# Two-layer gated cross-attention on eight cores: another order of the first loads and key products, and another place for two FFN clips

**Trace summary.** One profiled execution on the slowest core, in us unless ns is written; L12 is line 12 of the kernel. 1 busy time (PEld: TensorE's weight loads), 2 busy tenths in 40 slices (PEclk: granted clock), 3 DMA queues, 4 the chain that ended last, 5 costly groups with the idle time before them and its releaser, 6 DMA issues.

```text
span 379.4 us, 5155 instructions; the slowest of 8 cores (376.9 to 379.4 us)
## 1 busy us (share of the span) xinstructions
PE 367.3 (97%) x1861; PEld 302.6 (80%) x1861; DVE 298.3 (79%) x450; ACT 249.9 (66%) x425; POOL 67.8 (18%) x50
## 2 busy tenths in 40 slices
PE   7899999999999999999999999999988999999995
PEld 6687777887778787878787878988967997887774
DVE  1658647649877798989898989796799979889785
ACT  2626523254684889798898795962573888898941
POOL 1003114000301010101181435831711000000000
PEclk9899999999999999999999999999999999999999
DMA  7992723367951995989997667875910995956001
GB/s 176 282 340 80 250 82 105 111 229 182 308 172 18 335 292 175 279 221 315 268 318 190 228 159 244 218 202 171 287 40 0 232 294 182 220 184 212 0 1 50
DMA packets 23082, 72.57 MB, mean 191 GB/s; under 512 B 2640, under 2 KB 4000, under 8 KB 23056
## 3 DMA queue, kind: packets, MB, share of 16 engines
q1 hardware_dynamic: 23056, 72.24, 63.8%
HBM read 71.77 MB, written 0.46 MB: 190 GB/s over the span
## 4 chain that ended last, share of the span: by engine, by line
PE 76%; DVE 10%; ACT 8%; DMA 2%; issue 1%; POOL 1%; SPq 0%; DVEq 0%; ACTq 0%
PE bank L675 16%; PE bank L676 16%; PE bank L677 16%; PE bank L855 5%; PE bank L686 4%; PE bank L682 4%; PE bank L683 4%; PE bank L875 3%; PE bank L872 2%; DVE w_lo L1121 2%; PE bank L873 2%; ACT probs L1068 2%; DMA c_raw<-ctxT 2%; ACT probs L1072 2%; DVE wf_lo_values L1139 1%
## 5 line engine op out<-in xcount | busy, mean ns | idle before, releaser
L1121 DVE TENSOR_TENSOR w_lo<-w_raw,w_hi 128x1024 fp32r<-128x1024 f32 (+3 forms) x128 | 140.0, 1128 | 22.0 <-ACT w_hi L1018 17.6
L1018 ACT ACTIVATE w_hi<-w_raw 128x1024 fp32r<-128x1024 f32 (+3 forms) x127 | 121.3, 989 | 27.6 <-DMA w_raw<-wq 9.7
L675 PE MATMUL bank<-w_hi,xT 128*112 128x512 f32 (+1 forms) x148 | 55.7, 376 | 0.0
L677 PE MATMUL bank<-w_hi,xT 128*112 128x512 f32 (+1 forms) x148 | 55.6, 376 | 0.0
L676 PE MATMUL bank<-w_lo,xT 128*112 128x512 f32 (+1 forms) x144 | 54.0, 375 | 0.0
L675 PE MATMUL bank<-w_hi,cT 128*125 128x512 f32 (+1 forms) x120 | 47.4, 395 | 2.7 <-DVE w_lo L1121 2.7
L676 PE MATMUL bank<-w_lo,cT 128*125 128x512 f32 (+1 forms) x120 | 46.7, 389 | 0.0
L677 PE MATMUL bank<-w_hi,cT 128*125 128x512 f32 (+1 forms) x120 | 46.5, 388 | 0.0
L1068 ACT ACTIVATE probs<-bank,nmax 112x487 f32<-112x487 f32 x48 | 31.4, 667 | 5.3 <-DVE nmax L1272 5.0
L665 POOL TENSOR_SCALAR probs<-probs,rinv 112x487 f32<-112x487 f32 x12 | 8.3, 689 | 129.5 <-DVE rinv L1277 129.5
L677 PEld LDWEIGHTS bank<-w_hi,xT 128*112 128x112 f32 x148 | 25.8, 174 | 5.8
(11 more groups left out here) (173 smaller groups left out, 690.2 us busy)
## 6 DMA issues: line engine op xcount, KB each, us to landing
w_raw<-wo SPq DMA_DIRECT2D x44, 512.0 KB, 6.9
w_raw<-wq SPq DMA_DIRECT2D x32, 512.0 KB, 7.0
w_raw<-wq SPq DMA_DIRECT2D x16, 384.0 KB, 6.9
w_raw<-wv SPq DMA_DIRECT2D x8, 512.0 KB, 5.9
w_raw<-wf SPq DMA_DIRECT2D x8, 512.0 KB, 5.9
w_raw<-wk SPq DMA_DIRECT2D x7, 512.0 KB, 11.6
w_raw<-wv SPq DMA_DIRECT2D x8, 384.0 KB, 4.7
wf_raw_values<-wf SPq DMA_DIRECT2D x5, 512.0 KB, 6.4
```

The lines of the kernel that those rows point to most:

```text
L675: pe.matmul(out, stat[0], mov[0], start=start, stop=False)
L677: return pe.matmul(out, stat[1], mov[0], start=False, stop=stop)
L1018: act.activation(high_of(slab)[:, begun:], raw_of(slab)[:, begun:], ACT.Copy).then_inc(w_high, 1)
L1121: return dve.tensor_tensor(out, raw, f32(high), ALU.subtract)
```

**Timings so far.**

| What | Value |
|---|---|
| median of 3 runs | 381.16 us (380.4 to 421.0) |
| the profiled execution | 381.31 us |
| its span, slowest core (5) | 379.4 us (cores: 376.9 to 379.4) |
| TensorE busy | 367.3 us, 97% |
| VectorE, ScalarE, GpSimd busy | 79%, 66%, 18% |
| mean granted clock of the cores | 0.996 to 1.000 |
| chain that ended last | TensorE 76%, VectorE 10%, ScalarE 8%, DMA 2% |

**Computes.**

```python
x = x + tanh(g_xattn[0]) * attention0(layernorm(x), ctx)   # 32 heads, 8 key heads of 128, rms norm on q and k
x = x + tanh(g_ffn[0])   * ffn0(layernorm(x))              # both operands scaled and clipped to +-448, then x @ w
x = x + tanh(g_xattn[1]) * attention1(layernorm(x), ctx)   # 16 heads, 4 key heads of 96
x = x + tanh(g_ffn[1])   * experts(layernorm(x))           # low-rank experts, mixed by a softmax
# attention: kv = concat(ctx, x); k = kv @ Wk; v = kv @ Wv; softmax(q k^T * scale) v @ Wo
```

**Patch.** The first two context tiles are issued from ScalarE's queue, and SyncE's queue begins with the first halves of the slabs (0, 0) and (1, 0). A new step `KF` multiplies the first context tile with both of these, high by high first, then the second tile with the second halves. The remaining key slabs follow in the order (0, 1), (1, 1), (0, 2), (0, 3), (1, 2), (1, 3). The clips of the FFN tiles 5 and 6 stand before the layer norm of the FFN, and GpSimd no longer waits for the normed x before them. There are ten warm-up matmuls in place of twelve, the last products are cut into 512, 384 and 128 columns, and the tables of split places are new.

```diff
-WARM = 12
+WARM = 10
-UP_COLS = (slice(0, 384), slice(384, 768), slice(768, HID))
+UP_COLS = (slice(0, 512), slice(512, 896), slice(896, HID))
...
-    put("FIRST", 0)
-    put("CH", 0)
-    put("CH", 1)
+    for m in range(2):
+        put("FIRST", m)
+        put("CH", m)
...
+    for m in range(2):
+        multiply(("wk0", m, 0), "KF", m)
+    multiply(("wk0", 0, 1), "KV", "k", 0, 1)
+    multiply(("wk0", 1, 1), "KV", "k", 1, 1)
+    multiply(("wk0", 0, 2), "KV", "k", 0, 2)
+    turn_x(0)
+    multiply(("wk0", 0, 3), "KV", "k", 0, 3)
...
+    put("WP", 5)
+    put("WP", 6)
     put("LN", 1)
     put("XN", 1)
-    for k in range(5, KS - 1):
-        put("WP", k)
...
 CLIPS_AT = (
-    412,
+    399,
 )
...
-            sp.dma_start(raw_of(ring[0])[:, 0:BANK], source(ring[0])[:, 0:BANK]).then_inc(first_loaded, 16)
-            load_context(0)
-            sp.dma_start(raw_of(ring[0])[:, BANK:SLAB], source(ring[0])[:, BANK:SLAB]).then_inc(loaded[0], 16)
-            load_context(1)
-            for i in range(1, PAIRS):
-                load(i)
-                load_context(2 * i)
-                load_context(2 * i + 1)
+            for m in range(2):
+                sp.dma_start(raw_of(ring[m])[:, 0:BANK], source(ring[m])[:, 0:BANK]).then_inc(first_loaded[m], 16)
+            for m in range(2):
+                sp.dma_start(raw_of(ring[m])[:, BANK:SLAB], source(ring[m])[:, BANK:SLAB]).then_inc(loaded[m], 16)
+            load(2)
+            load_context(2)
+            load_context(3)
+            load(3)
+            load(4)
+            load_context(4)
+            load_context(5)
+            load(5)
+            load_context(6)
+            load_context(7)
...
-                    if e[1] == 5:
-                        pool.wait_ge(x_spread, 2)
...
+                elif e[0] == "KF":
+                    m = e[1]
+                    if m == 0:
+                        for c in range(2):
+                            weights = slab_tile(("wk0", c, 0), 0, BANK)
+                            pe.wait_ge(first_high, c + 1)
+                            if c == 0:
+                                pe.wait_ge(c_high, 1)
+                            for t in range(CT):
+                                pe.matmul(KV_BANKS["k", c][t][0:CR, :], tile(t, 0, 0), weights[0], start=True, stop=False)
+                            pe.wait_ge(first_low, c + 1)
+                            for t in range(CT):
+                                pe.matmul(KV_BANKS["k", c][t][0:CR, :], tile(t, 0, 0), weights[1], start=False, stop=False)
+                            if c == 0:
+                                pe.wait_ge(c_low, 1)
+                            for t in range(CT):
+                                done = pe.matmul(KV_BANKS["k", c][t][0:CR, :], tile(t, 1, 0), weights[0], start=False, stop=False)
...
+                    for c in range(2):
+                        wait_split(pe, ("wk0", c, 0))
...
+            for m in range(2):
+                act.dma_start(c_raw[:, m, :], io["ctxT"][:, m, :]).then_inc(c_loaded[m], 16)
```

More of the change, by code:

```diff
@@ L204, in schedule, with normed_keys @@
     put("XN", 0)
[L205 to L222, removed]
+    def normed_keys(c, tiles):
+        for t in tiles:
             put("KN", c, t)
@@ L225, in schedule, with turned_keys @@
                 put("KS", c, t - 1)
-        put("KS", c, tiles - 1)
+        if tiles[-1] == (KVT if c else CT) - 1:
+            put("KS", c, tiles[-1])
+    def turned_keys(c, tiles):
+        for t in tiles:
+            put("KT", c, t)
+            put("KH", c, t)
+    for m in range(2):
[5 more added lines that the diff above has]
+    multiply(("wk0", 0, 3), "KV", "k", 0, 3)
+    normed_keys(0, range(CT))
+    for i in range(PAIRS):
+        multiply(("wk0", 0, i), "KX", 0, i)
+    put("KN", 0, CT)
+    put("KS", 0, CT)
+    for i in range(2):
+        multiply(("wk0", 1, i), "KX", 1, i)
+    turned_keys(0, range(2))
+    multiply(("wk0", 1, 2), "KV", "k", 1, 2)
+    turned_keys(0, range(2, KVT))
+    multiply(("wk0", 1, 3), "KV", "k", 1, 3)
+    normed_keys(1, range(KVT))
     for j in range(PAIRS):
@@ L354, in with_splits @@
     return queue + [(kind, n) for _, n, kind in left]
-SLAB_STEPS = ("KV", "KX", "VB", "Q", "WO", "WE", "P1", "FF", "FE", "CS", "LOW", "UP")
+SLAB_STEPS = ("KF", "KV", "KX", "VB", "Q", "WO", "WE", "P1", "FF", "FE", "CS", "LOW", "UP")
 def flamingo(nc, io):
@@ L455, in flamingo @@
     c_loaded = [sem(f"ctx_loaded{k}") for k in range(KS)]
-    first_loaded, first_high, first_low = sem("first_loaded"), sem("first_high"), sem("first_low")
+    first_loaded = [sem(f"first_loaded{m}") for m in range(2)]
+    first_high, first_low = sem("first_high"), sem("first_low")
     x_loaded, small_loaded, stored = sem("x_loaded"), sem("small_loaded"), sem("stored")
@@ L608, in _ @@
                 (("S", 0, 7, G - 1), scored, (2,)), (("PV", 0, 7), weighted, (5, 6, 7))
-            for n in range(PAIRS, len(ring)):
+            for n in range(PAIRS + 2, len(ring)):
                 for event, done, places in dead:
@@ L738, in _ @@
                     done.then_inc(x_turned, 1)
+                elif e[0] == "KF":
[15 more added lines that the diff above has]
+                                done = pe.matmul(KV_BANKS["k", c][t][0:CR, :], tile(t, 1, 0), weights[0], start=False, stop=False)
+                        done.then_inc(multiplied, 1)
+                        continue
+                    for c in range(2):
+                        wait_split(pe, ("wk0", c, 0))
+                        if c == 0:
+                            pe.wait_ge(c_low, m + 1)
+                        for t in range(CT):
+                            done = product(KV_BANKS["k", c][t][0:CR, :], [tile(t, hl, m) for hl in range(2)], slab_tile(("wk0", c, 0), m, BANK), False, False)
+                    done.then_inc(multiplied, 1)
                 elif e[0] == "KV":
@@ L741, in _ @@
                     slab = (f"w{kind}0", c, j)
[L742 to L753, removed]
                     wait_split(pe, slab)
@@ L763, in _ @@
                         continue
-                    tiles = range(CT) if (kind, c, j) == ("k", 1, 0) else range(2) if (kind, c) == ("v", 1) and j >= 2 else range(KVT)
+                    tiles = range(CT) if (kind, c, j) == ("k", 1, 1) else range(2) if (kind, c) == ("v", 1) and j >= 2 else range(KVT)
                     for t in tiles:
@@ L1001, in _ @@
                 elif e[0] == "FIRST":
-                    act.wait_ge(first_loaded, 16)
-                    act.activation(high_of(slabs[0])[:, 0:BANK], raw_of(slabs[0])[:, 0:BANK], ACT.Copy).then_inc(first_high, 1)
+                    m = e[1]
+                    act.wait_ge(first_loaded[m], 16)
+                    act.activation(high_of(slabs[m])[:, 0:BANK], raw_of(slabs[m])[:, 0:BANK], ACT.Copy).then_inc(first_high, 1)
                 elif e[0] == "W":
@@ L1016, in _ @@
                         continue
-                    begun = BANK if e[1] == 0 else 0
+                    begun = BANK if e[1] < 2 else 0
                     act.activation(high_of(slab)[:, begun:], raw_of(slab)[:, begun:], ACT.Copy).then_inc(w_high, 1)
@@ L1131, in _ @@
                 elif e[0] == "FIRST":
-                    dve.wait_ge(first_high, 1)
-                    low_part(low_of(slabs[0])[:, 0:BANK], raw_of(slabs[0])[:, 0:BANK], high_of(slabs[0])[:, 0:BANK]).then_inc(first_low, 1)
+                    m = e[1]
+                    dve.wait_ge(first_high, m + 1)
+                    low_part(low_of(slabs[m])[:, 0:BANK], raw_of(slabs[m])[:, 0:BANK], high_of(slabs[m])[:, 0:BANK]).then_inc(first_low, 1)
                 elif e[0] == "W":
```

**Outcome.** Run time went up by 0.71%.

| What | before | changed |
|---|---|---|
| median time | 380.6 us (5 of 6 executions) | 383.3 us (2 of 6: 383.08 and 383.58) |
| ratio of the times | 1 | 1.0071 (95% interval 1.0049 to 1.0092) |
| spans of the cores, lowest / middle / highest | 376.0 / 377.0 / 379.8 us (100 cores) | 374.7 / 377.9 / 381.9 us (50 cores) |
| of these, mean granted clock at 0.9965 or below | 13% | 34% |

A forecast was written before the change was run, and what follows sets the result against it. The prediction took TensorE, busy 97% of the span, to set the time. From 381.2 us it took off 3.5 us at the start and added 1.2 us at the FFN, giving 378.9 us, between 375.8 and 382.2.

The forecast's parts named there:

- The start gives back about 3.5 us: First products of the kernel: of 4.4 us lost to idle and slow clock, about 3.5 us return and reach the end.
- The idle time of 2.70 us ahead of the tenth product: At the start: TensorE idle 2.70 us because the second context tile reached ScalarE only after a 4.00 us load wait.
- the slow stretch at 12 to 16 us: Right after the first idle gap: granted clock averaged 0.57 over 4 us, counted as 1.7 us lost.
- The other FFN split places and output columns I price at zero.: FFN split places other than the moved clips, and the output columns: claimed to change the time by zero.
- TensorE would wait about 2.5 us there: Transposes at 269.18 us: clips ahead of the row statistics on GpSimd make the root about 5 us late; 2.5 us wait.
- the 1.28 us wait that goes away: TensorE's wait at 278.73 us, claimed to vanish; set against the new 2.5 us wait, a net loss of 1.2 us.
- 1.7 us of slack: Transposes at 269.18 us: the delay they could take before TensorE waits, put at only some 1.7 us.
- The same queues and memory still feed it: First products: second weight half shares the stream with the context, so short waits of 0.6 to 1 us remain.
- The way to the other side, 382.6 us.: Counter-case: start gives only 1.5 us; transposes cost 2.5 us plus 1.7 us slow clock, against 1.3 us saved; no own chance.

**Why the prediction was wrong.**

The main cause of the slower time is two low splits that the new table of split places puts ahead of the statistics of x on VectorE. They make the normed x late, TensorE waits for it at its first transposes, 2.0 to 2.4 us on the slower cores, and on some of these it then runs 3.4 us at the lower of its two clock levels (1.2 GHz), which costs another 1.7 us. With nothing but these two splits put back behind the statistics, the wait was gone on the four cores profiled, the kernel took 379.27 us in the one execution that can be compared, instead of 383.08 and 383.58, and of 28 cores the middle one ended at 375.35 us and the slowest at 377.4, instead of 377.9 and 381.9 (of 50). A second wait, 1.64 us on every core behind five other low splits, adds to it; with three of these moved alone one execution took 378.55 us, so it is the cores and not the single times that tell the two apart: the middle fell to 376.4 us only, and the slowest of 20 cores was still at 379.7 us.

Point by point:

- **"The start gives back about 3.5 us, and since everything behind it is TensorE work, this reaches the end."** This is the step that failed. The idle time of 2.70 us ahead of the tenth product and the slow stretch at 12 to 16 us did go away on the slowest core profiled, whose first eighteen products ran without a gap. But the next step of that same stretch is not TensorE work alone: the transposes of x need VectorE's norm. The prediction had put the whole chain that ended last on TensorE and work on other engines at no worth, though the page before gives TensorE 76% of that chain and VectorE 10%. Before the change VectorE began its statistics as soon as x had landed (19.5 to 21.1 us). In the new order x landed at 22.3 to 24.6 us, and VectorE first did a split whose slab came later still, and began at 25.6 to 28.4 us. Averaged over eight cores each, the first scores started at 101.8 us instead of 101.3: the start gave back nothing. With the two splits moved they start at 99.0 us (four cores; 99.9 us over eight cores with the other three splits moved too), so what was there to gain was 1.4 to 2.3 us and not 3.5.

- **"The other FFN split places and output columns I price at zero."** The tables of split places were new throughout, not only around the FFN, and they held both of the waits that count: the one above, and five splits of 4.96 us in a row ahead of the last head group's low part, for which TensorE idles 1.64 us on every core. With three of those five moved alone, the middle of the cores' spans fell from 377.9 to 376.4 us. A table of places is the order of an engine's work, and pricing it at zero was pricing that order at zero.

- **"TensorE would wait about 2.5 us there, against the 1.28 us wait that goes away."** Here, at the transposes of the FFN, two clips moved ahead of the layer norm's root on GpSimd. The sum of this place came out near the forecast, but by luck. The stretch from the first scores to the transposes ahead of layer 1 grew by about 1.0 us (187.3 to 188.3), where 1.2 us were forecast. The wait at the transposes was only 0.2 to 0.6 us: the root was 0.4 to 2.1 us late and not 5. The clips began 4.5 to 6.3 us after the loads' issue, where 6 was estimated, and two of them took 7.4 us and not 8.37. The 1.64 us wait just before accounts for the growth (without it the stretch took 186.5 to 187.4 us on ten of twelve cores); it also makes VectorE and TensorE arrive later here, which hides the late clips. With that wait taken out, the root was about 5 us late on one of four cores, and TensorE waited 1.97 us there; with both sets of splits moved, the same held for one of eight cores, with 1.99 us. So the mechanism was right, and how far it bites depends on the wait before it and on when the loads land. The forecast's own terms, a root about 5 us late and 1.7 us of slack, give 3.3 us and not 2.5.

- **"The same queues and memory still feed it", with short waits left over.** The left-over waits for the first weights and context came to 0 to 1.8 us and differ by core; 0.6 to 1 us was expected. On one core of the changed kernel the 1.84 us wait at the first products had a stretch of 3.3 us at the lower clock level behind it, as the 2.70 us wait of the kernel before had. Putting the two context loads on ScalarE's queue in the old kernel alone gave a ratio of 0.9965 (0.9951 to 0.9980): this part of the change is a gain. With both sets of splits moved, the changed kernel took 378.73 us in one execution, where the kernel before took 379.89 us in the same set of runs. That gain of 1.2 us is no more than the loads alone had given, so no run here shows that the rest of the change gains any time.

- **The way to the other side, 382.6 us.** This was the prediction's strongest counter-case. It held the right parts, a start that gives less than hoped, a new wait and a slow clock stretch behind it, and was near the measured time. It put wait and stretch at the wrong transposes, those of the FFN and not those of the first layer, and its time lay outside the chosen range of 375.8 to 382.2 us.

An early entry of VectorE's queue that had to wait held a later one that could have run. The Trainium skill, "PSUM — Partial Sum Buffer", section "Engine vs sequencer instructions", states that the queues of ScalarE, VectorE and GpSimd are strictly first in, first out. The trace agrees: x was loaded 13.0 us after its issue at 9.3 us on core 4 of the changed kernel, and its statistics began 3.3 us later, at 25.64 us, right behind the split; with the split moved they began with a wait for x itself.

What stays open: the executions of 383.08 and 383.58 us, whose slowest cores ended at 381.2 and 381.7 us, have no profile; the slowest core with one ended at 379.7 us. On that core a further wait of 1.51 us, for a maximum over FFN weights from VectorE (`w_top`) just before the first scores, helped to make it late; no run took it out. And why the stretch from layer 1's transposes to the last block became 1.3 to 2.2 us shorter was not tried.

**What to carry to other kernels.**

When work is reordered so that one engine reaches a step sooner, look at every other engine that feeds this step and at what its own queue puts ahead of that feed; a tuned list of places is part of the change and has to be read entry by entry. A per-core kernel is timed by its slowest core, so read several cores of a profile: here the best core won about 1 us (375.6 or 376.0, by the set of runs, to 374.7) while the time lost 2.7 (380.6 to 383.3). And a wait that goes away may only uncover the one behind it, so price places along a stretch together and not one by one.

**What the runs showed of the hardware.**

A wait of TensorE can cost more than its length, when the clock drops behind it. Six profiled cores, of the changed kernel and of two variants that kept its two early splits, waited 2.0 to 2.4 us for the normed x of layer 0. Four of them then ran at 1.2 instead of 2.4 GHz (a granted clock of 0.5) for 3.3 to 3.4 us, and two, with 2.33 and 2.23 us, did not. Of the cores with waits of 0.3 to 1.7 us there, none did, nor did the two with 2.0 us at the transposes of the FFN; but one did after a wait of 1.84 us at its first products. So the length of the wait alone does not settle it. The 512-column matmuls then started 0.43 us apart instead of 0.23. The Trainium skill, "TensorE: Matmul & The Clock Gate", section "Wait — 56ns, not 53.3ns?", states 426.7 ns for that spacing at the lower level, and this trace agrees with its 0.43 us.

With the first loads on two queues, the first weight half landed in two groups of cores, at 4.6 to 5.0 us on cores 1, 2, 4 and 7 and at 5.8 to 6.4 us on cores 0, 3, 5 and 6 (the kernel before with only that change): one core of each neighbouring pair is early and the other late. On one queue the eight cores lay between 3.3 and 4.9 us without such a pattern. The late core of each pair also ended later: at 376.7 to 377.4 us against 374.8 to 375.8 us, and at 375.8 to 376.8 us against 373.1 to 375.3 us in the changed kernel with both sets of splits moved. Why the loads land so was not tried.
